# Three rounds per loop body, one register load for four tile offsets, shared weights in twelve pieces and later base loads in an expert stage

**Trace summary.** The page is one execution under the profiler, slowest core; times in us unless marked ns, Lnnn a source line. Parts: engine busy times, 40 slices in busy tenths (PEclk is TensorE's granted clock), DMA queues, the critical chain, the costliest instruction groups (busy, mean ns, idle before and its releaser), DMA issues.

```text
span 1092.5 us, 23414 instructions
## 1 busy us (share of the span) xinstructions
PE 825.0 (76%) x7274; PEld 512.4 (47%) x7275; DVE 614.0 (56%) x1645; ACT 456.9 (42%) x1025; POOL 377.9 (35%) x448
## 2 busy tenths in 40 slices
PE   2465858686868567167699999999999439887897
PEld 2233535353535334034466666666665215444454
DVE  5554746565656447064566666666664226655567
ACT  1243636363636334044455555555554013222232
POOL 3564454545454422700700000000002746655540
PEclk9767888888888869578899999999999659988899
DMA  8544454545454535423533333334332323433321
GB/s 241 150 142 120 128 162 136 162 136 163 136 162 120 165 87 142 135 62 113 191 110 125 125 125 125 125 125 125 125 125 86 103 68 116 121 104 109 107 78 39
DMA packets 115843, 137.05 MB, mean 125 GB/s; under 512 B 12800, under 2 KB 99712, under 8 KB 115776
## 3 DMA queue, kind: packets, MB, share of 16 engines
q1 hardware_dynamic: 100944, 97.32, 29.9%
q0 software_dynamic: 13968, 38.55, 11.4%
q10 hardware_dynamic: 864, 0.28, 0.2%
HBM read 75.15 MB, written 60.82 MB: 124 GB/s over the span
## 4 chain that ended last, share of the span: by engine, by line
PE 56%; another core or an unknown queue 20%; DVE 11%; issue 6%; ACT 4%; DMA 3%; SPq 0%; ACTq 0%; DVEq 0%
PE bank L1192 36%; PE bank L1507 3%; PE bank L1522 3%; DVE arena L987 3%; PE bank L1350 3%; PE bank L1278 2%; PE bank L1301 2%; PE bank L1292 1%; PE bank L1535 1%; PE bank L1534 1%; DMA arena<-in_jrow 1%; DVE arena L1148 1%; DVE arena L1034 1%; DVE arena L1157 1%
## 5 line engine op out<-in xcount | busy, mean ns | idle before, releaser
L1192 PE MATMUL bank<-whi,arena 128*128 (+1 forms) x1376 | 341.9, 305 | 53.2 <-DVE arena L1148 33.8
L616 POOL DMA_INDIRECT arena<-y_d,slot x128 | 129.8, 1014 | 379.8 <-DMA y_d<-arena 295.2
L1192 PE MATMUL bank<-wlo,arena 128*128 (+1 forms) x688 | 209.0, 304 | 0.6 <-issue 0.6
L987 DVE TENSOR_REDUCE arena<-bank 128x2 f32<-128x512 f32 (+1 forms) x192 | 124.2, 685 | 133.7 <-remote 90.5
L1192 PEld LDWEIGHTS bank<-whi,arena 128*128 128x128 f16 x1376 | 140.0, 102 | 125.1 <-DVE arena L1148 40.9
L670 ACT ACTIVATE arena<-bank 128x512 f32<-128x512 f32 x192 | 105.3, 592 | 181.6 <-remote 125.6
L790 ACT ACTIVATE arena<-bank 128x512 f32<-128x512 f32 (+1 forms) x48 | 28.6, 596 | 189.1 <-remote 95.2
L1192 PE MATMUL bank<-xhi,whi 128*128 128x512 f16 (+1 forms) x272 | 98.8, 363 | 11.4 <-issue 8.1
L1192 PE MATMUL bank<-xlo,whi 128*128 128x512 f16 (+1 forms) x272 | 98.2, 361 | 7.1 <-issue 7.1
L1192 PE MATMUL bank<-xhi,wlo 128*128 128x512 f16 (+1 forms) x272 | 97.9, 360 | 7.1 <-issue 7.0
L1139 DVE SCALAR_TENSOR_TENSOR arena<-bank,arena 128x512 f32<-128x512 f32 (+1 forms) x48 | 33.2, 691 | 116.9 <-ACT arena L790 41.6
(11 more groups left out here) (181 smaller groups left out, 1437.0 us busy)
## 6 DMA issues: line engine op xcount, KB each, us to landing
arena<-xs_d SPq DMA_DIRECT2D x144, 128.0 KB, 2.0
y_d<-arena SPq DMA_DIRECT2D x144, 128.0 KB, 1.9
qk_d<-arena SPq DMA_DIRECT2D x96, 128.0 KB
arena<-qk_d SPq DMA_DIRECT2D x64, 192.0 KB
whi<-in_wall SPq DMA_DIRECT2D x8, 608.0 KB, 6.1
wlo<-in_wall SPq DMA_DIRECT2D x8, 608.0 KB
arena<-in_x SPq DMA_DIRECT2D x16, 256.0 KB
base_d<-arena SPq DMA_DIRECT2D x16, 256.0 KB
```

The lines of the kernel that those rows point to most:

```text
L616: nc.gpsimd.indirect_dma_start(yg[:, g % 2, t, k * H:(k + 1) * H], None, y_d, bass.IndirectOffsetOnAxis(slot[:, j:j + 1], 0))\
L987: V.tensor_reduce(nm[:, a, qt, e, i:i + len(pairs)], bank[BANK_N[gu % 2]][:, :].rearrange("p (h k) -> p h k", k=nk * P), AX_X, ALU.max, ne ...
L1192: last = mm(dst, a, b, start=start and n == 0, stop=stop and n == 3 * len(pairs) - 1, **more)
```

**Starting point.**

| | before |
|---|---|
| time, median of three runs | 1105.36 us |
| the profiled execution: its time, its span | 1094.3 us, 1092.5 us |
| mean granted TensorE clock, as a share of full | 0.864 |
| TensorE matmul busy | 825.0 us (76%) |
| VectorE busy | 614.0 us (56%) |
| ScalarE busy | 456.9 us (42%) |
| GpSimd busy | 377.9 us (35%) |
| from 520 to 540 us: TensorE busy, granted clock, DMA | 13.30 of 20 us, 0.83, 202 GB/s |
| from 540 to 560 us | 16.63 of 20 us, 1.00, 104 GB/s |
| from 700 to 760 us | 59.10 of 60 us, 1.00, 127 GB/s |

**Computes.**

```python
def block(x):                       # x: [16, 256, 256]
    xn = layernorm(x)
    return x + attn(xn) + ffn(xn)   # attn: 16 heads, latent key/value of 128, ALiBi bias

def ffn(x):                         # E, K, I, SI = 16, 4, 176, 704
    probs = softmax(x @ gate_w.T)
    w, idx = top_k(probs, K);  w = w / w.sum()
    combine = (one_hot(idx, E) * w[..., None]).sum(1)
    shared = (silu(x @ sg.T) * (x @ su.T)) @ shared_down.T * sigmoid(x @ shared_gate_vec.T)
    sparse = sum over e of (silu(x @ g_e.T) * (x @ u_e.T)) @ down_e.T * combine[:, e:e+1]
    return shared + sparse
```

**Change tried.** ScalarE, VectorE and TensorE loop over bodies of three rounds. TensorE loads the offsets of four tiles in one register load, at the third step of the first tile of a round, into one of three sets of four registers. The shared weights are loaded and converted in twelve pieces of 384 columns, one after each of the first twelve rounds, which stand ahead of the loop on ScalarE and VectorE. SyncE issues the tile loads of round 1 behind the first piece alone; the wait for the attention's results in base_d comes after the twelfth piece, and the three loads from base_d are spread over the remaining rounds.

```diff
@@ -52,7 +52,9 @@
 W_ALL = W_R + KC * RPAD
 CH = 2 * FW
 SMALL = [(W_ALL - CH, CH), (W_Q, W_ALL - CH - W_Q)]
-SHARED = [(c, CH) for c in range(W_F, W_Q, CH)]
+PIECE = CH // 4
+SHARED = [(c, PIECE) for c in range(W_F, W_Q, PIECE)]
+BODY = 3
 REGION = TILES + 1
 DUMMY = E * REGION
 DRAM_TILES = DUMMY + E
@@ -231,7 +233,7 @@
         slotf, b = view(8704, [TILES * TOPK])
         over, b = view(b, [TILES * TOPK])
         gap, b = view(b, [TILES * TOPK])
-        held = [view(at, [CH])[0] for at in (1024, 1024 + CH, 7168)]
+        held = [view(at + i * PIECE, [PIECE])[0] for at in (1024, 1024 + CH, 7168) for i in range(CH // PIECE)]
         a = 11280
         xgh, a = view(a, [2, KC * P], F16)
         xgl, a = view(a, [2, KC * P], F16)
@@ -368,11 +370,12 @@
             for g in range(-STEPS - 3, STEPS * (B + 2) + 1):
                 yield g, g // STEPS, g % STEPS
 
-        def expert_rounds(eng, steps, between=None):
+        def expert_rounds(eng, steps, between):
 
 
             last = SLOT_TILES // U
-            peeled = len(SHARED) if between else 1
+            peeled = len(SHARED)
+            assert peeled % BODY == last % BODY == 0
 
             def take(i, u, k):
                 n = i * U + u - k
@@ -385,12 +388,12 @@
                 for u in range(U):
                     for k in range(4):
                         take(i, u, k)
-                if between:
-                    between(i)
-            with eng.Fori(peeled, last) as i:
-                for u in range(U):
-                    for k in range(4):
-                        take(i, u, k)
+                between(i)
+            with eng.Fori(peeled // BODY, last // BODY) as i:
+                for j in range(BODY):
+                    for u in range(U):
+                        for k in range(4):
+                            take(i * BODY + j, u, k)
             for u in range(3):
                 for k in range(4):
                     take(last, u, k)
@@ -486,28 +489,37 @@
                     sp.wait_ge(zero_in, 16 * (E + 1))
                     for u in range(U):
                         tile_in(0, u)
-                    for i, (c, w) in enumerate(SHARED):
-                        sp.dma_start(held[i], wall[:, c:c + w]).then_inc(held_in[i], 16)
-
-            sp.wait_ge(bs_done, 16 * B)
+
+            def shared_piece(i):
+                c, w = SHARED[i]
+                sp.dma_start(held[i], wall[:, c:c + w]).then_inc(held_in[i], 16)
+
             base_v = base_d.rearrange("(g b) p h -> g p b h", b=BG)
 
             def base_load(g):
                 sp.dma_start(yout[:, g % 3].rearrange("p (b t) h -> p b (t h)", b=BG), base_v[g]).then_inc(base_in[g % 3], 16)
-
-            for g in range(3):
-                base_load(g)
 
             def tile_out(i, u):
                 sp.wait_ge(y_done[u % 2], i * (U // 2) + u // 2 + 2)
                 sp.dma_start(y_v[i * U + u], yb[:, u]).then_inc(ys_done[u], 16)
 
-            for u in range(U):
-                tile_in(1, u)
-            with sp.Fori(2, SLOT_TILES // U) as i:
+            def expert_round(i):
                 for u in range(U):
                     tile_in(i, u)
-                    tile_out(i - 2, u)
+                    if not isinstance(i, int) or i >= 2:
+                        tile_out(i - 2, u)
+
+            shared_piece(0)
+            for i in range(1, len(SHARED)):
+                expert_round(i)
+                shared_piece(i)
+            sp.wait_ge(bs_done, 16 * B)
+            bounds = [len(SHARED) + i * (SLOT_TILES // U - len(SHARED)) // 4 for i in range(5)]
+            for g in range(4):
+                with sp.Fori(bounds[g], bounds[g + 1]) as i:
+                    expert_round(i)
+                if g < 3:
+                    base_load(g)
             for i in range(SLOT_TILES // U - 2, SLOT_TILES // U):
                 for u in range(U):
                     tile_out(i, u)
@@ -1492,38 +1504,38 @@
             pe.wait_ge(pair_done, E)
             pe.wait_ge(te_done, 1)
 
-            offs = [pe.alloc_register(f"expert_columns{u}") for u in range(U)]
-
-            def expert(n, u):
-                pe.reg_load(offs[u], texp[0:1, bass.ds(n, 1)])
-
-            def columns_of(u):
-                return pe.snap(offs[u], min_val=0, max_val=E * EW)
-
-            def rows(n, u, rounds):
+            offs = [[pe.alloc_register(f"expert_columns{b}_{u}") for u in range(U)] for b in range(BODY)]
+
+            def experts(i, b):
+                pe.reg_load(offs[b], texp[0:1, bass.ds(i * U, U)])
+
+            def columns_of(b, u):
+                return pe.snap(offs[b][u], min_val=0, max_val=E * EW)
+
+            def rows(n, u, rounds, b):
                 pe.wait_ge(xg_in[u], rounds * 16 + 16)
                 pe.wait_ge(xgl_done, n + 1)
                 for c in range(KC):
                     last = nc.tensor.transpose(bank[u % 2][:, c * P:(c + 1) * P], xg[:, u, c * P:(c + 1) * P], idf[:, :])
                 last.then_inc(tx_ps, 1)
 
-            def gate_up(n, u):
-                off = columns_of(u)
+            def gate_up(n, u, rounds, b):
+                off = columns_of(b, u)
                 pe.wait_ge(xgl_done, n + 3)
                 pe.wait_ge(h_done, n + 1)
                 three(bank[2 + u % 2][:, 0:GU],
                       [((xgh[:, u % 2, c * P:(c + 1) * P], xgl[:, u % 2, c * P:(c + 1) * P]),
                         [w[:, bass.ds(off + c * GU, GU)] for w in (whi, wlo)]) for c in range(KC)]).then_inc(gu_ps, 1)
 
-            def turn(n, u):
+            def turn(n, u, rounds, b):
                 pe.wait_ge(h_done, n + 3)
                 pe.wait_ge(htl_done, n + 1)
                 for c in range(2):
                     last = nc.tensor.transpose(bank[4 + u % 2][:, c * P:(c + 1) * P], hx[:, u % 2, c * P:(c + 1) * P], idf[:, :])
                 last.then_inc(th_ps, 1)
 
-            def down(n, u, rounds):
-                off = columns_of(u)
+            def down(n, u, rounds, b):
+                off = columns_of(b, u)
                 pe.wait_ge(htl_done, n + 3)
                 pe.wait_ge(y_done[u % 2], rounds * 2 + u // 2 + 1)
                 y = bank[6 + u % 2][:, 0:H]
@@ -1537,26 +1549,28 @@
 
             last_round = SLOT_TILES // U
 
-            def take(i, u):
+            def take(i, u, b):
                 for k, stepk in enumerate((rows, gate_up, turn, down)):
                     n = i * U + u - k
-                    if k == 2 and not (isinstance(i, int) and i * U + u >= SLOT_TILES):
-                        expert(i * U + u, u)
+                    if k == 2 and u == 0 and not (isinstance(i, int) and i >= last_round):
+                        experts(i, b)
                     if isinstance(i, int) and not 0 <= n < SLOT_TILES:
                         continue
-                    r = i if u >= k else i - 1
-                    if k in (0, 3):
-                        stepk(n, (u - k) % U, r)
+                    if u >= k:
+                        stepk(n, u - k, i, b)
                     else:
-                        stepk(n, (u - k) % U)
-
-            for u in range(U):
-                take(0, u)
-            with pe.Fori(1, last_round) as i:
+                        stepk(n, (u - k) % U, i - 1, (b - 1) % BODY)
+
+            assert last_round % BODY == 0
+            for i in range(BODY):
                 for u in range(U):
-                    take(i, u)
+                    take(i, u, i)
+            with pe.Fori(1, last_round // BODY) as r:
+                for b in range(BODY):
+                    for u in range(U):
+                        take(r * BODY + b, u, b)
             for u in range(3):
-                take(last_round, u)
+                take(last_round, u, 0)
 
 
             def shared_up(i):
```

**Effect.** New time over old: 0.9632, so faster.

The changed kernel takes 1059.76 us (median of ten runs, 1050.42 to 1065.04) against 1099.87 us for the kernel before in the same session: a ratio of 0.9632, 95% interval 0.9593 to 0.9671, or some 40 us less. The forecast was 1085 us, with 1074 to 1097 as its range. In three kernels of the table further down (the load of seven, the pieces of 1,536 columns, all loads ahead) one of the runs behind the median was a slow one, which the ratio leaves out.

What follows compares the result with a forecast made beforehand. The prediction took the expert stage to be bound by TensorE, busy 59.10 of 60 us. Turns 11.5, offset loads 4 and entry 6 summed to 21.5 us; it took 20, predicting 1085 us, 8 times in 10 between 1074 and 1097.

Steps and rivals of the forecast that it cites:

- forecast sum of 21.5 us: Expected saving from turns (11.5 us), offset loads (4 us) and entry (6 us), of which the forecast took 20 us.
- Matmuls cover part of the gap; I count 0.04 us for 108 tiles, 4 us: Expert stage, before second transposes: three of four offset loads go, their 0.18 us gaps partly covered; 4 us saved.
- A turn costs 0.48 us, 24 turns fewer, 11.5 us.: TensorE's expert loop: 35 one-round passes become 11 three-round ones, each turn costing 0.48 us; 11.5 us saved.
- The entry, 6 us: Start of the expert stage: stands of 9.4 us go, twelve smaller conversions may give back 3 us; 6 us counted.
- the second round's rows, standing behind three weight loads and three base loads, held TensorE up: Expert entry: TensorE stands 6.23 us for rows queued behind three 768 KB weight loads and three 512 KB base loads.
- the conversions of a whole piece made the later stands: Expert entry: TensorE stands 1.42 and 1.73 us where ScalarE and VectorE convert a whole 1,536-column piece between rounds.
- The base loads and the shared stage should not change: Base loads, spread behind round 12, and the shared stage: no change expected.
- The way to the other side: Looped tiles: more register work and a dearer four-register load add 0.2 us to each of 132, giving 1121 us; slower 0.06.

Runs made afterwards that it cites:

- all loads ahead: The changed kernel, but SyncE issues all twelve pieces and the three base loads ahead of the rows of round 1; 1076.52 us, ratio 0.9826.

**Why the prediction was wrong, though its direction was right.**

The main cause of the 40 us: TensorE loaded each tile's weight offset with a register load of its own, and each of these loads held its instruction stream. With a load a tile put back alone in the changed kernel, the expert stage took 290.2 us instead of 268.3. One load of four offsets a round takes 0.62 to 0.65 us out of a round of 8.4 us, which over the tiles behind the entry (the first 16 tiles) makes 20 of the stage's 40.9 us. The rest is the order and size of the loads at the entry, 11.5 us, the longer bodies, 6 to 7 us, and the faster tiles within the entry, 2.9 us. Against the forecast sum of 21.5 us the loads brought 16 us more, the entry 5.5 more and the faster tiles there 2.9 more, the turns some 5 less; the turns, counted too high, made up for a part of the loads, counted too low, and that the two errors partly cancelled was luck.

The four corners of the loop, all with the changed entry, mean of 21 rounds in us:

| | a load a tile | one load of four | difference |
|---|---|---|---|
| bodies of one round | 8.405 | 7.751 | 0.654 |
| bodies of three rounds | 8.181 | 7.557 | 0.624 |
| difference | 0.224 | 0.194 | |

The kernel with bodies of one round and one load of four has three register moves a round besides. The two parts of the change in TensorE's loop nearly add. From the first transposes of tile 17 to those of tile 144 the corners take 266.6, 246.1, 259.7 and 240.0 us: grouping the loads is worth 20.5 or 19.7 us, the longer bodies 7.0 or 6.2 us.

- "Matmuls cover part of the gap; I count 0.04 us for 108 tiles, 4 us", of the register loads that go. This is the step that failed. The gaps in the weight loads came to 22.1 us for 122 loads in the profile before, 0.18 us each; a load that goes is worth 0.65 / 3 = 0.22 us. The matmuls covered nothing of that: 108 gaps of 0.18 us are 19.4 us, and the loads that went were worth 19.7 to 20.5. The gaps were the price almost as they stood, and the discount had no row under it.
- "A turn costs 0.48 us, 24 turns fewer, 11.5 us." The 0.48 us were read from a kernel with a load in every tile, and the two slow tiles of each round were put down to the turn alone. With the old loads, bodies of three save 0.224 us a round, which is 0.34 us for each turn that goes; with grouped loads 0.29 us, the three register moves of a round included, and a whole round of one-round bodies then loses only 0.23 us to turn, load and moves. So the term was 6 to 7 us, and the tile inside the body, taken as 1.98 us, was itself 0.10 us longer than the 1.88 us that it takes without a load. The same view that priced the loads had a line for the turns, weight loads in front of the first transposes, 564 to 828 us before the change, which the forecast did not use:

```profile
PEld bank L1507 <- issue: 12.6, 31, 0.4
```

It has one gap of 0.41 us a round; 24 of them are 9.8 us, still more than the 6 to 7 us measured.
- "The entry, 6 us": 9.4 us of stands less 3 us given back by twelve conversions. With TensorE's loop alone put back as before, the entry still gained 11.5 us. Nothing was given back: in the changed kernel TensorE is busy 19.95 and 20.00 of 20 us there. And the stand cost more than its 6.23 us: the tile behind it started at 531.77 and the next at 535.50, 3.73 us, before the change; from 531.7 to 535.6 us the granted clock was 0.50, the lower of the two levels, after TensorE had stood. In the changed kernel it does not stand, and the clock is 1.00.
- That the second round's rows, standing behind three weight loads and three base loads, held TensorE up was right in the order and wrong in part of the cause. With all pieces and base loads put back ahead of them, TensorE stood 10.25 us for these rows, and the entry took 40.7 instead of 28.4 us. But the trace before the change shows SyncE waiting, between the last write to base_d (the attention's result) and the first load from it:

```profile
519.26 0.33 SPq L454 DMA_DIRECT2D base_d<-arena  x1
524.16 1.40 SPq L496 DMA_DIRECT2D arena<-base_d  x3
526.06 6.90 SPq L446 DMA_DIRECT2D arena<-xs_d  x5
```

It waited 4.6 us for that write, and the rows were issued from 526.06 us on, after TensorE's stand had begun (525.5). The three weight loads, issued from 514.83 on with a median of 5.7 us to landing, were over by then: from 523.4 to 524.2 us the DMA engines moved 8 GB/s. So what stood ahead of the rows was the wait for base_d, then the base loads. Whether the weight loads had made the write to base_d late, and what the wait and the base loads cost each, was not tried.
- That the conversions of a whole piece made the later stands was right too: with pieces of 1,536 columns TensorE stood 1.11, 1.96 and 2.34 us, and the entry took 37.1 us. Order and size overlap: undone one at a time they cost 12.3 and 8.8 us, while both together had won 11.5 us with the old loop of TensorE.
- "The base loads and the shared stage should not change" was right as far as the profiles tell: from the last tile to the end, the eight profiles, one of each kernel, lie between 261 and 272 us, 264.0 before the change and 271.2 after it.
- The way to the other side, a load of four dearer than four loads, did not come: one load of four was 0.62 to 0.65 us cheaper. Yet one load of seven in each round made the kernel slower than before, 1107.07 us, ratio 1.0135, with one tile of each round 1.4 to 1.9 us longer.

The Trainium skill, page "DMA: Bandwidth & Descriptors", section "Latency and other measured facts", gives a register load a floor of about 600 ns and says that the compiler unrolls four times by default to spread it. The trace agrees that one load for four tiles pays, by 0.62 to 0.65 us for three loads that go; the floor itself no run here shows. The Trainium skill's page "Runtime: NRT & Kernel Launch", section "Instruction fetch mechanics", puts register loads from device memory at about 200 ns a register even in bulk. If that held for these loads, from on-chip memory, grouping would save nothing; the measurement decides against it here.

**What to carry to other kernels.**

Where an engine is nearly always busy and yet its weight loads show small gaps put down to issue, price the register loads by those gaps in full (here 0.18 us a gap, 0.22 us measured) and the turns by somewhat less (0.41 us a gap, 0.34 measured): group the loads by four first, and take longer bodies second. A busy share of 98% from modelled ends does not say that a tile can't be shorter: here 480 matmuls fitted into the 60 us that had held 432. At the entry of a stage, issue what the first rounds wait for ahead of what only later stages need, and ahead of the waits that belong to it, cut side work into pieces that fit one round, and count a stand of TensorE with the time at the lower clock behind it.

**What the runs showed of the hardware that was not expected.**

A register load of four words cost less than four loads of one by 0.62 to 0.65 us, but a load of seven, at an address that is not a multiple of four words, kept TensorE's weight loads idle for 1.79 us; with the register moves and the load of four in its place the round was 7.751 instead of 9.043 us. In the kernel with the load of seven the other three tiles of a round took 1.88 us, and the turn ahead of one of them did not show at all. ScalarE and VectorE, with 36.02 and 42.77 us busy of 60, followed tiles 10% faster without a stand of TensorE.
